# Attention and expert block: turned parts spread between the products, the border to the distances loaded ahead

## What was changed

In `projections` TensorE's work is put in another order: the six turnings of parts of a sequence stood in two runs of three, and now each stands between two products or near one; the product of q or k is issued in two halves, and so is that of v. Turning the next sequence's h comes before the last half product of k. ScalarE's and VectorE's orders follow. VectorE's normalisation is split in `take_stats` and `normalise`, with other work between them. The table of the distances and the first two quarters of the keys of `distances` get buffers and semaphores that outlive `projections`; SyncE loads them after sequence 12, and GpSimd doubles their rows. `projections` no longer waits at its end for its stores of rows, v and h (their semaphores are now its own), and the last sequence's rows of k are stored ahead of the last `ad_nat` stores. `distances` loads its first q after its keys, and the rest of the first q between its first tile's copies.

```diff
...
@@ -316,6 +323,17 @@
                                      nat[:, i, s * D:(s + 1) * D].rearrange("p r t n -> p r (t n)")
                                      ).then_inc(n_stored[i][s], 16)
+                def load_early():
+
+                    sp.dma_start(tab[:], tab_d[:, :]).then_inc(tab_loaded, 16)
+                    for s in range(3):
+                        sp.wait_ge(n_stored[1][s], 16)
+                    for c in range(2):
+                        for row, first, rows in LOADED:
+                            sp.dma_start(k_early[row:row + rows, c].rearrange("r l n -> r (l n)"),
+                                         n_d[1][0, first:first + rows, c * QW:(c + 1) * QW, :].rearrange("r l n -> r (l n)")
+                                         ).then_inc(k_loaded[c], 16)
+
                 def store_rows(b, i):
                     u = b % 2
                     for s in range(3):
@@ -336,9 +354,12 @@
                     sp.wait_ge(vs_done, b + 1)
                     sp.dma_start(v_d[b], vs[:, u].rearrange("p h t d -> p (h t d)")).then_inc(v_stored[u], 16)
                     store_rows(b, 0)
+                    if b == nb - 1:
+                        store_rows(b, 1)
                     if b % GB == GB - 1:
                         store_nat(b // GB, 0)
-                store_rows(nb - 1, 1)
+                    if b == EARLY:
+                        load_early()
                 store_nat(NG - 1, 1)
                 for u in range(2):
@@ -379,6 +400,15 @@
                     if b + 2 < nb:
                         load(b + 2)
+                pool.wait_ge(h_done, nb)
+                for c in range(2):
+                    pool.wait_ge(k_loaded[c], LOADS)
+                    for n, (row, source, rows) in enumerate(COPIED):
+                        nc.gpsimd.tensor_copy(k_early[row:row + rows, c].rearrange("r l n -> r (l n)").bitcast(F32),
+                                              k_early[source:source + rows, c].rearrange("r l n -> r (l n)").bitcast(F32)
+                                              ).then_inc(k_copied[c], 1)
+                        pool.wait_ge(k_copied[c], n + 1)
+
             @block.tensor
             def _(pe):
                 pe.wait_ge(ident_done, 1)
@@ -395,52 +425,63 @@
                                                        ident[:])
                     last.then_inc(tr_done, 1)
-                def make_qk(b, i):
-                    u = b % 2
-
-                    if i == 0:
-                        pe.wait_ge(hT_done, b + 1)
-                    later(pe, rest_done, 2 * (b - 1) + i + 1)
-                    for c in range(KC):
-                        for k in range(KC):
-                            last = nc.tensor.matmul(pQ[i][:, c, :], wqk[:, i, k, c * P:(c + 1) * P],
-                                                    hT[:, u, k, :], start=(k == 0), stop=(k == KC - 1))
-                    last.then_inc(qk_done, 1)
-
-                def make_v(b):
-                    u = b % 2
-                    for t in range(TT):
+                def make_qk(b, i, c):
+                    u = b % 2
+
+                    if c == 0:
+                        if i == 0:
+                            pe.wait_ge(hT_done, b + 1)
+                        later(pe, rest_done, 2 * (b - 1) + i + 1)
+                    for k in range(KC):
+                        last = nc.tensor.matmul(pQ[i][:, c, :], wqk[:, i, k, c * P:(c + 1) * P],
+                                                hT[:, u, k, :], start=(k == 0), stop=(k == KC - 1))
+                    if c == KC - 1:
+                        last.then_inc(qk_done, 1)
+
+                def make_v(b, half):
+                    u = b % 2
+                    for t in range(2 * half, 2 * half + 2):
                         for k in range(KC):
                             last = nc.tensor.matmul(pV[:, t, :], hT[:, u, k, t * P:(t + 1) * P], wv[:, k, :],
                                                     start=(k == 0), stop=(k == KC - 1))
-                    last.then_inc(v_done, 1)
-
-                def turn_parts(b, i):
-                    u = b % 2
-                    for s in range(3):
-                        m = 6 * b + 3 * i + s
-                        pe.wait_ge(part_done[s], 2 * b + i + 1)
-
-                        if m >= 2:
-                            out, value = n_out(m - 2)
-                            pe.wait_ge(out, value)
-                        for t in range(TT):
-                            for c in range(KC):
-                                src = part[:, u, i, s, c, :].rearrange("p (m t) -> p t m", t=TT)[:, t, :]
-                                last = nc.tensor.transpose(pN[m % 2][:, t, c, :], src, identb[:])
-                        last.then_inc(n_turned, 1)
+                    if half:
+                        last.then_inc(v_done, 1)
+
+                def turn_part(b, i, s):
+                    u = b % 2
+                    m = 6 * b + 3 * i + s
+                    pe.wait_ge(part_done[s], 2 * b + i + 1)
+
+                    if m >= 2:
+                        out, value = n_out(m - 2)
+                        pe.wait_ge(out, value)
+                    for t in range(TT):
+                        for c in range(KC):
+                            src = part[:, u, i, s, c, :].rearrange("p (m t) -> p t m", t=TT)[:, t, :]
+                            last = nc.tensor.transpose(pN[m % 2][:, t, c, :], src, identb[:])
+                    last.then_inc(n_turned, 1)
                 turn(0)
                 for b in range(nb):
-                    make_qk(b, 0)
-                    make_v(b)
+                    make_qk(b, 0, 0)
                     if b:
-                        turn_parts(b - 1, 1)
-                    make_qk(b, 1)
+                        turn_part(b - 1, 1, 0)
+                    make_qk(b, 0, 1)
+                    if b:
+                        turn_part(b - 1, 1, 1)
+                    make_v(b, 0)
+                    if b:
+                        turn_part(b - 1, 1, 2)
+                    make_v(b, 1)
+                    make_qk(b, 1, 0)
+                    turn_part(b, 0, 0)
                     if b + 1 < nb:
                         turn(b + 1)
-                    turn_parts(b, 0)
-                turn_parts(nb - 1, 1)
+                    make_qk(b, 1, 1)
+                    turn_part(b, 0, 1)
+                    turn_part(b, 0, 2)
+                for s in range(3):
+                    turn_part(nb - 1, 1, s)
             @block.scalar
             def _(act):
@@ -485,19 +526,20 @@
                 take_root(1)
                 empty(0)
                 for b in range(nb):
+                    if b:
+                        empty_parts(b - 1, 1, 0)
                     first_part(b, 0)
+                    if b + 2 < nb:
+                        take_root(b + 2)
                     second_part(b, 0)
                     if b:
-                        empty_parts(b - 1, 1, 0)
                         empty_parts(b - 1, 1, 2)
-                    first_part(b, 1)
+                    empty_parts(b, 0, 0)
                     if b + 1 < nb:
                         empty(b + 1)
-                    empty_parts(b, 0, 0)
-                    if b + 2 < nb:
-                        take_root(b + 2)
+                    first_part(b, 1)
+                    empty_parts(b, 0, 2)
                     second_part(b, 1)
-                    empty_parts(b, 0, 2)
                 empty_parts(nb - 1, 1, 0)
                 empty_parts(nb - 1, 1, 2)
@@ -530,6 +572,16 @@
                         last = nc.vector.bn_aggr(mv[:, u, t, :], st[:, u, t, :])
                     then(last)
                     nc.vector.tensor_scalar_add(var[:, u], mv[:, u, :, 1], EPS_LN).then_inc(root_in, 1)
+                    assert count[0] == 2
+
+                def normalise(b):
+                    u = b % 2
+                    then, count = counted(b, 2)
+
+                    def root_of():
+
+                        dve.wait_ge(root_out, b + 1)
+
                     inverse_root(nc, then, inv[:, u], var[:, u], root_of, root[:, u], tmp[:, u])
                     later(dve, h_step, b - 1)
@@ -573,25 +625,28 @@
                     to, src = nat_of(b, m)
                     nc.vector.tensor_copy(to, src).then_inc(n_out_dve, 1)
-                normalise(0)
-                normalise(1)
+                for b in range(2):
+                    take_stats(b)
+                    normalise(b)
                 for b in range(nb):
+                    if b + 2 < nb:
+                        take_stats(b + 2)
                     take_rest(b, 0)
+                    if b:
+                        empty_parts(b - 1, 1)
                     third_part(b, 0)
                     take_v(b)
-                    if b:
-                        empty_parts(b - 1, 1)
                     if b + 2 < nb:
                         normalise(b + 2)
+                    empty_parts(b, 0)
```

(88 more changed lines are left out.)

## The program it belongs to

```
h = layernorm(x) * (1 + ca) + sa                 # [16, 512, 256]
q, k, v = h @ Wq + bq, h @ Wk + bk, h @ Wv + bv   # by head: [16, 16, 512, 16]
pos_emb = dist_emb[l - r + M - 1]                 # [l, r, 16]
rel_q = einsum("bhld,lrd->bhlr", q, pos_emb)
rel_k = einsum("bhrd,lrd->bhlr", k, pos_emb)
scores = (q @ k.T + rel_q + rel_k) / sqrt(D)
...                                               # softmax, output, norms, routed experts
```

## Where the time went without the edit

| | |
|---|---|
| measured time | 3011.77 us, median of 3 (3010.65 to 3013.47) |
| time of the profiled execution | 3005.55 us |
| span of the profiled execution | 3003.6 us |
| busy over the span | PE 85%, DVE 67%, POOL 65%, ACT 54% |
| the projections | from about 50 to 360 us |
| one whole product of q or k on PE, and one of v | 3.65 us, 3.62 us |
| border, nothing computed | about 360 to 394 us |
| busy share of the 16 DMA engines, 360 to 400 us | full (345, 341, 327 and 352 GB/s in its four stretches of 10 us) |

### Profiler output for the unedited kernel

One profiled execution on the slowest core, in us unless ns is written; L12 is line 12 of the kernel. 1 busy time (PEld: TensorE's weight loads), 2 busy tenths in 40 slices (PEclk: granted clock), 3 DMA queues, 4 the chain that ended last, 5 costly groups with the idle time before them and its releaser, 6 DMA issues. The chain is left out here.

```text
span 3003.6 us, 53461 instructions
## 1 busy us (share of the span) xinstructions
PE 2540.8 (85%) x19084; PEld 1742.9 (58%) x19084; DVE 2004.2 (67%) x5643; ACT 1625.8 (54%) x2069; POOL 1958.9 (65%) x1599
## 2 busy tenths in 40 slices
PE   4887658888888878499999999999999679999998
PEld 2554447777777767366666666666666444555553
DVE  4665437777777767466666666666666478888884
ACT  1444446666556556277777777777777412222222
POOL 2333166555665565398888888988888545655664
PEclk7998857787777777599999999999999889999999
DMA  3577589999999999999999999999999422222210
GB/s 115 184 252 266 196 280 387 395 395 381 387 401 384 379 402 384 326 308 283 291 293 289 291 294 296 298 292 288 286 282 303 170 77 74 74 74 81 74 46 23
DMA packets 298375, 773.57 MB, mean 258 GB/s; under 512 B 36072, under 2 KB 102960, under 8 KB 256512
## 3 DMA queue, kind: packets, MB, share of 16 engines
q1 hardware_dynamic: 276880, 659.84, 63.3%
q10 hardware_dynamic: 14576, 87.25, 10.6%
q0 software_dynamic: 6656, 23.07, 2.1%
HBM read 417.39 MB, written 352.63 MB: 256 GB/s over the span
## 5 line engine op out<-in xcount | busy, mean ns | idle before, releaser
L1107 DVE CUSTOM_DVE_ANT_1 t_neg<-t_ps,t_r 128x512 f32<-128x512 f32 x1024 | 677.6, 686 | 355.2 <-issue 354.6
L906 POOL TENSOR_SCALAR t_neg<-t_neg,t_low 128x512 f32<-128x512 f32 x512 | 793.0, 1563 | 105.4 <-DVE t_low L1107 99.6
L1028 PE MATMUL t_pt<-t_ident,t_neg 128*128 128x128 f32 x4096 | 626.7, 275 | 53.4 <-POOL t_neg L906 49.2
L1154 ACT ACTIVATE t_eT<-t_pt 128x1024 f32<-128x1024 f32 x512 | 524.5, 1024 | 258.3 <-PE t_pt L1028 251.8
L1028 PEld LDWEIGHTS t_pt<-t_ident,t_neg 128*128 128x128 f32 x4096 | 502.3, 142 | 177.3 <-POOL t_neg L906 85.7
L1472 PE MATMUL e_pX<-e_we,e_h2T 128*128 128x512 f32 x1024 | 455.8, 596 | 14.6 <-DVE e_even L1680 14.6
L1016 PE MATMUL t_ps<-t_kb,t_qa 96*128 96x512 bf16 x1024 | 397.9, 389 | 49.8 <-POOL t_kb L943 31.9
L791 DVE TENSOR_TENSOR d_r<-d_pq,d_r 128x1024 f32<-128x1024 f32 x256 | 298.9, 1218 | 155.1 <-ACT d_r L761 124.8
L1144 ACT ACTIVATE t_neg<-t_neg,t_low 128x512 f32<-128x512 f32 x512 | 368.7, 720 | 52.5 <-DVE t_low L1107 52.5
L791 DVE TENSOR_TENSOR ad_nat<-d_pq,ad_nat 128x1024 f32<-128x1024 f32 x256 | 299.2, 1218 | 125.0 <-ACT ad_nat L761 96.2
L659 POOL COPY d_q<-d_q 32x2048 f32<-32x2048 f32 x104 | 196.2, 1887 | 281.0 <-DMA d_q<-q_by_place_scratch 277.6
(11 more groups left out here) (154 smaller groups left out, 3268.0 us busy)
## 6 DMA issues: line engine op xcount, KB each, us to landing
t_r<-r_scratch SPq DMA_DIRECT2D x1024, 256.0 KB, 7.7
r_scratch<-d_r SPq DMA_DIRECT2D x128, 1024.0 KB, 9.9
r_scratch<-ad_nat SPq DMA_DIRECT2D x128, 1024.0 KB, 7.8
d_q<-q_by_place_scratch ACTq DMA_DIRECT2D x52, 256.0 KB, 5.6
ad_nat<-q_by_place_scratch ACTq DMA_DIRECT2D x52, 256.0 KB, 6.3
q_rows_scratch<-a_part SPq DMA_DIRECT2D x16, 768.0 KB, 4.7
k_rows_scratch<-a_part SPq DMA_DIRECT2D x16, 768.0 KB, 3.7
q_by_place_scratch<-ad_nat SPq DMA_DIRECT2D x6, 2048.0 KB, 11.5
```

The costliest lines, as they stand in the source:

```text
L906: nc.gpsimd.tensor_scalar(neg[:, j % RING, t, :], neg[:, j % RING, t, :], low[:, j % RING, t:t + 1], None, ALU.subtract).then_inc(pool_sub, 1)
L1028: last = nc.tensor.transpose(p_t[t // 2][:, t % 2, c, :], neg[:, j % RING, t, c * P:(c + 1) * P], ident[:])
L1107: nc.vector.tensor_tensor_reduce(out=neg[:, j % RING, t, :].rearrange("p (c r) -> p c r", r=TB), in0=p_s[t % 2][:].rearrange("p (c r) -> p ...
L1154: nc.scalar.activation(to, p_t[half][:], ACT.Exp, scale=(1.0 if half else -1.0)).then_inc(exped, 1)
```

## Measured

Run time went down by 1.6%.

The changed kernel takes 2959.99 us (median of 4, 2954.3 to 2969.39) beside 3011.21 us of the kernel before: a ratio of 0.9838 (95% interval 0.9805 to 0.9871). The profiled executions have spans of 3003.6 and 2952.5 us, 51.1 us apart.

A forecast was written before the change was run, and what follows sets the result against it. TensorE was taken to set the projections' pace, with waits for ScalarE's copies: 57 - 11 - 10, some 35 us gained, plus 7 us at the border. 3011.8 - 35 - 7 = 2970 us, range 2953 to 2991.

The forecast's parts named there:

- a product of 1.8 us between two turned parts hides the copy: Projections: a half product between turned parts outlasts ScalarE's copy, so most of 3.5 us waits per sequence should go.
- the v sums would hold h's turning: Projections: turning h, now before the last product, waits for VectorE's late v sums, 0.7 us per sequence, 11 us in all.
- the stores after eight sequences eat 10 us of the gain: Projections: copies still wait for the first eight sequences' stores, 15.2 us before; arriving sooner costs about 10 us of gain.
- The 57 us of waits that were entered as gain: Projections, 60 to 350 us: TensorE's 29 waits for ScalarE's copies, 56.9 us, counted as gain before deductions.
- the sum: Whole kernel: 3011.8 us less 35 in the projections and 7 at the border gives 2970 us; distances keep their length.
- The border: Projections to distances: first product could start 13 us earlier after SyncE's last store; shared DMA engines leave 7 us.

## Afterwards

### Why the prediction was right

**The main cause.** It is the order of work in the projections. With that order alone the kernel took 2965.98 us (ratio 0.9863), with the changed border alone 2998.70 us (0.9964), with both 2959.99 us (0.9838). Before, TensorE turned three parts in a row through two PSUM buffers and waited 1.51 and 1.99 us per sequence for ScalarE's copies, 56.9 us in all; now each part is turned beside a product, and these waits are 4.4 us. The period of a sequence went from 17.81 to 15.21 us. The opposite trial bears it out: with three parts of q in a row again the wait came back (0.76 us) and the time rose from 2959.99 to 2978.12 us.

**That a product of 1.8 us between two turned parts hides the copy: right, but only with the other engines' orders changed as well,** and the argument did not say so. With TensorE's order alone the kernel took 3088.54 us, 80 us more than the 3008.48 us of the kernel before beside it; 68 us of them lie in the projections. ScalarE's copy of the first turned part stood behind a part whose product had moved later (up to 7.21 us of idle ScalarE per sequence), TensorE waited some 6 us per sequence in place of 3.5, and the granted clock fell to 0.83 to 0.91. The Trainium skill, "Perfetto Trace Analysis", section "Tensor Engine Instruction (MATMUL, LD_WEIGHTS)", calls ScalarE, VectorE and GpSimd "strict FIFO"; this trace agrees, with a copy begun at 142.27 us that was ready after the turning at 136.97. Most of TensorE's waits there, 27.5 of 32.6 us from 60 to 190 us, were for ScalarE; whether ScalarE's order would have been enough without VectorE's was not run.

**That the v sums would hold h's turning, 0.7 us per sequence and 11 us in all: right in kind, a little small.** It is 0.92 us, 15.0 us over the stage. With v's sums ahead of VectorE's third part the wait is 0.30 us and the kernel takes 2949.69 us, so two thirds of it were VectorE's order.

**That the stores after eight sequences eat 10 us of the gain: too little.** The 57 us of waits that were entered as gain held some 11.5 us (1.51, 4.78 and 5.17) of the very period in which these stores pass. That period did not get shorter by them; it grew by 4.4 us, from 30.43 to 34.83. The stores took about 16 us from the sum, since the copies' waits for them grew (on ScalarE from 15.2 to 23.3 us).

**What was missing from the sum: the clock.** The sum counted waits at one speed. In five of 13 regular periods of before (a period is one sequence, 17.8 us) the granted clock fell from 1.00 to 0.50 (2.4 to 1.2 GHz) right behind the 1.99 us wait, and the next product took 5.35 us in place of 3.65; a sixth, behind the waits for the stores, began with the clock still at 0.50, and its product took 6.18 us. These six took 19.5 us. With the waits gone it stayed at 1.00 up to the stores and in the regular periods behind them. That is 10.2 of the 39.4 us that the projections gained. With the border alone changed, the waits and the 5.35 us products were both still there. The Trainium skill, "TensorE: Matmul & The Clock Gate", section "A second HAM failure mode: psum-queue depth-cycling", describes a kernel whose short idle times between groups, from cycling through PSUM banks, made the clock swing between its two levels; the trace agrees in kind. The clock left out (10 us) and the stores priced too low (6 us) work against each other: 35 us were predicted for the stage (57 - 11 - 10 is 36) and 39.4 measured, and that they lie so close is in part luck.

**That splitting the normalisation was no term of the sum: nearly right.** Undone, it costs 7 us (2966.94 us) and the period grows by 0.55 us. GpSimd's addition of h then slides into VectorE's third part, which takes 2.93 us in place of 1.48, and a turned part waits 0.55 us for it; but the wait for v's sums is 0.42 us shorter there, so the waits in the trace do not account for the whole 0.55 us, and the cause stays in part open.

**The border (from the projections to the first distance product), 7 us of a possible 13: right, but for a reason that was only half named.** From SyncE's last issued store to the first product it takes 0.9 us in place of 14.0, the 13 us. But SyncE's issuing of the last stores, 29.0 us long both times, began 5.5 us ahead of the end of computing before and begins 2.1 us ahead of it now, since the last rows of k stand in front; that costs 3.4 us, so the product starts 9.6 us sooner after the end of the projections (27.8 us after TensorE's and ScalarE's last work at 320.3, before 37.4 us after 360.5). From there to the first stored tile it takes 26.6 us in place of 23.6, and in this stretch lie six loads that ScalarE has to issue before its first copy, 7 us while the DMA engines move 285 to 343 GB/s. Counted from the last copy of a turned h, the first tile is stored 7.5 us sooner. That the loads are the cause of the loss was not run apart. The first product came 0.9 us after SyncE had issued its last store (347.19 us), while stores and loads still kept the DMA engines full: the issuing of the last stores ends the stage, not their landing.

**The sum.** The predicted 2970 us were 10 us above the measured median: in the traces 4 of them lie in the projections and 4 in the distances, which the argument left as they were. Those last 4 us are within scatter: the changed distances stage, the same in five traces, took 811.5 to 817.2 us. Executions of the changed kernel lie up to 15 us apart, so the rest says nothing.

### What to carry to other kernels

Where an engine waits for a buffer that another must empty, put its other work between the uses of that buffer, and move the emptying to the right place in the other engine's program in the same step: half of such a change can cost more than the whole brings. Price waits of TensorE of about two microseconds (1.99 us here) with the clock in view, since the next product may run at half speed. Look for the wait that comes next, here VectorE's v sums, which one swapped line shortened by two thirds.

### What the runs showed of the hardware that was not expected

- In the kernel before, five of the twelve waits of 1.99 us in the regular periods were followed by some 3 us at 0.50 of the clock; with the border alone changed it was again five, in the same sequences. What picks these five no run shows. With 0.76 and 1.11 us of waiting per sequence no such fall was seen from 60 to 180 us; the same kernel had one at 246 us, behind a wait of 2.20 us.
- VectorE's subtraction of two SBUF tensors (1.23 us undisturbed) took 2.93 us when it began during GpSimd's addition from SBUF, and the other way about GpSimd's addition of h took 3.38 us (median before) in place of 2.37 (median after) where that subtraction ran beside it. The Trainium skill, "SBUF — State Buffer", section "Who interferes with whom", says that a VectorE instruction with two SBUF inputs contends with a GpSimd instruction that reads SBUF, and that the order of issue decides who blocks; both halves of that are in these traces.
- Six loads issued by ScalarE took 7 us (347.99 to 355.05) while stores filled the DMA engines, and its first copy of a distance product, which TensorE waited 6.22 us for, stood behind them.
